# A fused three-layer decoder: the last block's small operations, three bias rows and the order of both ends

## The chip, the cores and the metric

One core of a Trainium2 chip runs the whole kernel. The metric is the device time of one execution in microseconds (us), the median of several. The engines work side by side, each through its own queue of instructions, and meet through semaphores: TensorE (PE; its loads of stationary operands are shown as PEld), VectorE (DVE), ScalarE (ACT), GpSimd (POOL), and the queue SP that issues the transfers.

## The reference

The input `x` is 128 x 64 rows of 128 features (8192 tokens), `ctx` has the same shape. Three layers follow each other, each with a residual and a layer norm.

1. Attention with random features: queries and keys of two heads of 64 go through 128 features exp(z - max z), a causal sum over the 64 positions of a sequence gives numerator and denominator, the output product and a layer norm with gamma and beta follow, and then an MLP (128 to 512 to 128, relu).
2. Retention: queries from the first layer's result, keys and values from `ctx`, rotated by sines and cosines of the position, scores times a decay mask, times the values.
3. A gated recurrent cell. It runs over the 128 sequences one after another, with a state of 64 x 128: forget and input gates (sigmoids) and a candidate (tanh) from x and the state, c = f c + i g. What comes out is tanh(x Wo + c_final Uo + bo): every token's output needs the state after the last of the 128 steps.

```
def step(c, xt):
    ft = sigmoid(xt @ wf.T + c @ uf.T + bf)
    it = sigmoid(xt @ wi.T + c @ ui.T + bi)
    gt = tanh(xt @ wc.T + c @ uc.T + bc)
    return ft * c + it * gt, None
h = tanh(einsum('tbi,oi->tbo', x, wo) + c_final @ uo.T + bo)
```

## The kernel before

The tokens are cut into 32 blocks (`NB`) of 256 (`BT`), four sequences each, so one block holds four steps of the cell. Everything of one block is some thirty small functions on PE and as many on the other engines; each is named after what it makes and takes the block's number. A product in float32 is three passes of rounded parts (`three`, L409 to L411): low times high, high times low, high times high. So each activation is kept as a high part (`x1_high`, `x2_high`, on ACT) and a low part, the difference (`x1_low` L2982, `x2_low` L2994, on POOL). POOL can't take the difference from the matmul's result as it lies, so ACT first copies it (`keep_x1T`, `keep_x2T` L1525) and POOL subtracts from the copy. `turned_queries` (POOL, L2926) adds the cosine part `q_c` and the sine part `q_s`; `variance_u`, `variance_s1`, `variance_s2` (POOL) add epsilon to a variance, `root_...` raises it to -1/2.

The work is pipelined over blocks. In one turn PE does the features of block i, the attention of i-1, the MLP of i-2 and i-3, the retention of i-3 and i-4 and the cell of i-4 and i-5. The order of the calls is written out by hand for each engine, and each engine runs its list strictly in that order. It has three parts: a start written call by call, a loop over i = 6 to 26 (21 turns) with the function `body(i)`, and an end written call by call that finishes blocks 22 to 31 and then runs out on the cell. SP has such a list of loads too (`load_ctx` L302, `load_xT` L308, `load_x_mlp` L314, `load_x_attn` L322); each waits until its buffer is free.

The names that the change and the prediction touch. On PE: `second_layer0` (L531) and `second_layer1` (L541), the MLP's second product; `step0` to `step3` (`gate_matmul`, L416), the products of the state with the gates' weights, `_cand` and `_gates`; `gates_of_x_lo` (L724) and `gates_of_x` (L737), the gates' part from x2; `turn_u`, `turn_x1`, `turn_x2` (L423), transposes; `project_z` and `project_vqk` (three passes of 512 columns); `keys`, `queries`, `retention_scores` (L553); `attend0` and `attend1` (L656, L664); `retained_values` (L672); `keep_warm` (L405), products whose result nobody reads. On ACT: `keep_keys` (three copies, L1452 and L1454), `keep_rv` (L1505), the tanh operations of each step. On DVE: `add_retained` (L2073), `cell_in`, `cell_keep` and `cell_state` of each step, the statistics and normalisations, `add_mlp` (L2277).

At the end the output is made in units of two or four tiles of 128 tokens. `tokens(n)` (L430) is x2 Wo of unit n; its bias row is added by a product with a row of ones (L478, L484 and L490 for units 0, 1 and 2, inside `tokens0` to `tokens2`). After step 3 of block 31 the last state goes into units 0 to 2 directly (`state_direct`, L508 to L518), and for the units from 3 on `state_sum` makes state times Uo plus the bias once; DVE splits it into a high and a low part, and `state_part(n)` (L1277) adds both. Then ACT takes tanh (L1943), DVE adds the residual and makes statistics, POOL the roots (L3218 to L3225), ACT and others scale (L1955), and SP stores.

Of the kernel before, what the change touches and what calls it, by code (L numbers as in the profile page):

```python
# [54 lines left out]
def program(nc, x_rows, x_cols, ctx_cols, weights, out_bias, consts, out):  # L55
# [19 lines left out]
    with ExitStack() as ctx:  # L75
# [132 lines left out]
        def gate(g, k):  # L208
# [16 lines left out]
         cand2_mm, gates2_mm, cand3_mm, gates3_mm, omega0_mm, omega1_mm, value_w0_mm, beta_mm) = (  # L225
# [4 lines left out]
                             "cand2_mm", "gates2_mm", "cand3_mm", "gates3_mm", "omega0_mm", "omega1_mm",  # L230
                             "value_w0_mm", "beta_mm"))
# [5 lines left out]
         tanh_f3_a, qk_hi_a, omega_hi0_a, omega_hi1_a, value_hi_a, w1_hi) = (  # L237
# [5 lines left out]
                             "tanh_c3_a", "tanh_i3_a", "tanh_f3_a", "qk_hi_a", "omega_hi0_a", "omega_hi1_a",  # L243
                             "value_hi_a", "w1_hi"))
# [6 lines left out]
         cell_keep3_v, state3_v, omega_lo0_v, value_lo_v, state_0, warm_v) = (  # L251
# [7 lines left out]
                             "omega_lo0_v", "value_lo_v", "state_0", "warm_v"))  # L259
# [20 lines left out]
        def _(sp):  # L280
# [68 lines left out]
            load_x_attn(24)  # L349
            load_xT(25)  # L350
            load_ctx(22)
            load_ctx(23)
            load_xT(26)
            load_x_mlp(24)
            load_x_attn(25)
            load_xT(27)
            load_x_mlp(25)
            load_ctx(24)
            load_x_mlp(26)
            load_x_attn(26)  # L360
            load_xT(28)
            load_x_attn(27)
            load_ctx(25)
            load_x_mlp(27)
            load_xT(29)
            load_x_attn(28)
# [6 lines left out]
            load_ctx(28)  # L373
            load_x_mlp(29)
            load_x_attn(30)
            load_x_attn(31)
            load_ctx(29)
# [20 lines left out]
        def _(pe):  # L398
# [43 lines left out]
            def omega_product0():  # L442

                r = slice(0 * DH, 1 * DH)
                pe.matmul(OMEGA[0][:, 0:P], w("aq_T")[r, :], w("omega_T")[r, :], start=True, stop=True)
                mm = pe.matmul(OMEGA[0][:, P:2 * P], w("ak_T")[r, :], w("omega_T")[r, :], start=True, stop=True)
                mm.then_inc(omega0_mm, 1)

            def omega_product1():

                pe.wait_ge(omega_in, 16)
# [3 lines left out]
                mm.then_inc(omega1_mm, 1)  # L455

            def value_product0():

                r = slice(0 * DH, 1 * DH)
                pe.matmul(VALUE_W[0][:, 0:P], w("av_T")[r, :], w("ao")[r, :], start=True, stop=True).then_inc(value_w0_mm, 1)  # L460

            def value_product1():

                pe.wait_ge(front_in, 16)
                r = slice(1 * DH, 2 * DH)
                pe.matmul(VALUE_W[1][:, 0:P], w("av_T")[r, :], w("ao")[r, :], start=True, stop=True)
# [7 lines left out]
            def tokens0():  # L474

                pe.wait_ge(bo_in, 16)
                tokens(0)
                pe.matmul(tiles(OUT_Z[0], 0), ones_row[:], each_tile(bo_row[:], 0), start=False, stop=False, skip_group_check=True)  # L478

            def tokens1():  # L480

                pe.wait_ge(bo_in, 16)
                tokens(1)
                pe.matmul(tiles(OUT_Z[1], 1), ones_row[:], each_tile(bo_row[:], 1), start=False, stop=False, skip_group_check=True)  # L484

            def tokens2():

                pe.wait_ge(bo_in, 16)
                tokens(2)
                pe.matmul(tiles(OUT_Z[2], 2), ones_row[:], each_tile(bo_row[:], 2), start=False, stop=False, skip_group_check=True)  # L490
# [5 lines left out]
            def tokens4():  # L496

                tokens(4)

# [191 lines left out]
            def project_z1(b):  # L691

                if first(b):
                    pe.wait_ge(omega_lo0_v, 1)
# [23 lines left out]
            def gates_of_x_lo(b):  # L718

                pe.wait_ge(x2hi_a, b + 1)  # L720
# [19 lines left out]
            def step0_cand(b):  # L740

                if first(b):
                    pe.wait_ge(state_0, 1)
# [7 lines left out]
            def body(i):  # L751

                pe.wait_ge(qc_v, i - 3)
                pe.wait_ge(qs_v, i - 3)
# [42 lines left out]
            keep_warm(GATE[:, 0:4 * P], 4)  # L797
# [2490 lines left out]
```

## Time and profile before

| what | value |
| --- | --- |
| median of 3 runs | 529.64 us (529.53 to 529.98) |
| the profiled execution, its own time | 528.74 us |
| its span, first to last instruction | 527.0 us |
| PE busy | 506.0 us (96% of the span), 6172 matmuls |
| DVE busy | 448.8 us (85%), 1851 instructions |
| ACT busy | 440.1 us (84%), 1392 |
| POOL busy | 322.4 us (61%), 586 |
| mean granted TensorE clock | 0.991 of 2.4 GHz |

A row of the timeline gives the start in us from the span's first instruction, the length in us, the engine, the line, the operation, output and inputs with their shapes, and how many instructions of one kind in a row were put together; a bracket at its end gives the idle time of the engine ahead of it and what ended it. Ends of matmuls are modelled and run over the start of the next one, so the distance between two starts tells more than a length. DMA issues of SP stand as SPq.

### The profile page before, as it was taken

To read this page: it belongs to the slowest core of one execution; us is meant where nothing else is said; L and a number is where in the kernel's file an instruction comes from. 1 tells how busy PE (TensorE), PEld (TensorE's weight loads), DVE (VectorE), ACT (ScalarE), POOL (GpSimd) and SP (SyncE) were. 2 spreads that over 40 slices of the span, in tenths; PEclk is the share of its full clock that TensorE was granted. 3 is DMA by queue.
4 is the path that set the end of the run, shared out by engine and by line. 5 is a ranking of instruction groups with operands and counts; after the bars stand their busy time and mean duration, and the time that the engine had idled before them with its cause. 6 is when DMAs were issued, how large, how long until landed. Compare 5 with 4: busy or idle time off the path is not lost.

```text
span 527.0 us, 18007 instructions
## 1 busy us (share of the span) xinstructions
PE 506.0 (96%) x6172; PEld 446.7 (85%) x6172; DVE 448.8 (85%) x1851; ACT 440.1 (84%) x1392; POOL 322.4 (61%) x586
## 2 busy tenths in 40 slices
PE   8999999999999999999999999999999999999990
PEld 5778889999999999999999999999888888876780
DVE  3669899989999999998999998998888899864697
ACT  4687889999998998999999899998888888753597
POOL 1247576667666666666666666765656666671386
PEclk9999999999999999999999999999999999999996
DMA  5101111110111111111011111110111101100034
GB/s 199 52 22 42 42 43 42 41 39 23 39 40 40 40 40 40 40 40 35 25 39 40 40 40 40 30 45 25 52 42 42 33 11 34 32 2 2 18 143 160
DMA packets 21643, 23.60 MB, mean 45 GB/s; under 512 B 2401, under 2 KB 19426, under 8 KB 21474
## 3 DMA queue, kind: packets, MB, share of 16 engines
q1 hardware_dynamic: 21602, 23.08, 14.1%
q8 instruction: 22, 0.36, 0.3%
q14 instruction: 19, 0.16, 0.1%
HBM read 18.88 MB, written 4.19 MB: 44 GB/s over the span
## 4 chain that ended last, share of the span: by engine, by line
PE 81%; ACT 8%; DVE 5%; issue 1%; DMA 1%; POOL 1%; SPq 0%; POOLq 0%; DVEq 0%
PE gate_banks L416 9%; PE bank L409 8%; PE bank L411 7%; PE bank L410 7%; PE banks L531 5%; PE banks L541 5%; PE gate_banks L737 4%; PE banks L656 3%; PE bank L423 3%; PE bank L578 3%; PE bank L585 3%; PE banks L664 3%; PE bank L592 3%; ACT x_all L1955 2%; PE bank L672 2%; PE banks L423 2%
## 5 line engine op out<-in xcount | busy, mean ns | idle before, releaser
L416 PE MATMUL gate_banks<-state,gate_u 128*64 128x64 f32 x1536 | 69.9, 225 | 1.1 <-DVE state L2120 0.8
L416 PEld LDWEIGHTS gate_banks<-state,gate_u 128*64 128x64 f32 x1536 | 57.2, 137 | 10.7 <-DVE state L2120 1.9
L409 PE MATMUL bank<-sw_hi,x_lo 128*128 128x512 f32 x128 | 56.7, 443 | 0.0
L410 PE MATMUL bank<-sw_lo,x_hi 128*128 128x512 f32 x128 | 50.7, 396 | 0.0
L411 PE MATMUL bank<-sw_hi,x_hi 128*128 128x512 f32 x128 | 50.7, 396 | 0.0
L2994 POOL TENSOR_TENSOR x_lo<-x2T_all,x_hi 128x256 fp32r<-128x256 f32 x32 | 23.6, 738 | 24.5 <-ACT x_hi L1338 24.5
L1344 ACT ACTIVATE hidden<-bank,b_beta 128x256 f32<-128x256 f32 x64 | 26.8, 472 | 12.3 <-PE bank L411 12.3
L2936 POOL TENSOR_TENSOR x_lo<-xT,x_hi 128x256 fp32r<-128x256 f32 x32 | 23.4, 732 | 20.1 <-ACT x_hi L1370 20.1
L2982 POOL TENSOR_TENSOR x_lo<-x1T,x_hi 128x256 fp32r<-128x256 f32 x32 | 23.3, 728 | 20.3 <-ACT x_hi L1493 14.7
L531 PE MATMUL banks<-wts,hidden 128*64 128x128 f32 x512 | 33.7, 274 | 0.4 <-DVE q_c L2210 0.4
L541 PE MATMUL banks<-wts,hidden 128*64 128x128 f32 x512 | 33.4, 273 | 0.0
L2965 POOL TENSOR_TENSOR ve<-mv,ln_eps 128x2 f32<-128x2 f32 x32 | 6.3, 196 | 42.3 <-DVE mv L1993 42.3
L3005 POOL TENSOR_TENSOR ve<-mv,ln_eps 128x2 f32<-128x2 f32 x32 | 6.2, 195 | 42.2 <-DVE mv L1993 42.2
L1987 DVE BATCH_NORM_STATS2 st<-banks 128x6 f32<-128x128 f32 x128 | 31.0, 283 | 0.4
L411 PEld LDWEIGHTS bank<-sw_hi,x_hi 128*128 128x128 f32 x128 | 24.2, 189 | 5.7
L541 PEld LDWEIGHTS banks<-wts,hidden 128*64 128x64 f32 x512 | 29.0, 137 | 0.0
L531 PEld LDWEIGHTS banks<-wts,hidden 128*64 128x64 f32 x512 | 27.5, 137 | 1.3 <-DVE q_c L2210 0.8
L2203 DVE TENSOR_TENSOR q_s<-banks,con 64x256 f32<-64x256 f32 x64 | 27.0, 422 | 1.8 <-PE banks L411 0.4
L1461 ACT ACTIVATE hidden<-banks,b_beta 128x256 f32<-128x256 f32 x64 | 26.8, 471 | 1.9 <-PE banks L411 1.2
L409 PEld LDWEIGHTS bank<-sw_hi,x_lo 128*128 128x128 f32 x128 | 24.3, 190 | 3.7 <-ACT hidden L1344 0.7
L423 PE MATMUL bank<-con,x 128*128 128x128 f32 x128 | 26.4, 287 | 0.7 <-DVE x L1999 0.5
L2931 POOL TENSOR_TENSOR ctx_lo<-ctxT,ctx_hi 128x256 fp32r<-128x256 f32 x32 | 23.3, 728 | 3.7 <-ACT ctx_hi L1363 3.7
(229 smaller groups left out, 1960.7 us busy)
## 6 DMA issues: line engine op xcount, KB each, us to landing
xT<-x_cols SPq DMA_DIRECT2D x32, 128.0 KB, 2.1
x_mlp<-x_rows SPq DMA_DIRECT2D x32, 128.0 KB, 2.1
x_attn<-x_rows SPq DMA_DIRECT2D x32, 128.0 KB, 2.1
ctxT<-ctx_cols SPq DMA_DIRECT2D x32, 128.0 KB, 2.1
out<-x_all SPq DMA_DIRECT2D x14, 256.0 KB, 2.0
wts<-weights SPq DMA_DIRECT2D x1, 1285.0 KB, 7.2
out<-x_all SPq DMA_DIRECT2D x4, 128.0 KB, 1.7
con<-consts SPq DMA_DIRECT2D x1, 320.0 KB, 4.6
```

The lines of the kernel that those rows point to most:

```text
L409: pe.matmul(dst, lhs_lo, rhs_hi, start=start, stop=False, skip_group_check=not start)
L410: pe.matmul(dst, lhs_hi, rhs_lo, start=False, stop=False, skip_group_check=not start)
L411: return pe.matmul(dst, lhs_hi, rhs_hi, start=False, stop=True, skip_group_check=not start)
L416: mm = pe.matmul(gate(g, k)[half, :], gate_u[:, g, half], state[:], start=False, stop=True, skip_group_check=True)
L423: mm = pe.transpose(dst[:, t * P:(t + 1) * P], src[:, t, :], ident)
L531: mm = pe.matmul(Y[half, t * P:(t + 1) * P], hidden[:, f, t * P:(t + 1) * P][:, half], w("w2")[:, f * P:(f + 1) * P], start=(f == 0 and t ...
L541: mm = pe.matmul(Y[half, t * P:(t + 1) * P], hidden[:, f, t * P:(t + 1) * P][:, half], w("w2")[:, f * P:(f + 1) * P], start=(f == 0 and t ...
L1344: ins = act.activation(hidden[:, f, :], HID[f // 2][:, (f % 2) * BT:(f % 2 + 1) * BT], ACT.Relu, bias=b1[:, f:f + 1])
L1461: ins = act.activation(hidden[:, f, :], HID[f // 2][:, (f % 2) * BT:(f % 2 + 1) * BT], ACT.Relu, bias=b1[:, f:f + 1])
L1987: ins = dve.bn_stats(st[n][:, t, :], src[t] if isinstance(src, list) else src[:, t, :])
L2203: ins = dve.tensor_tensor(q_s[to, :].rearrange(three_dims, s=STEPS), Q[of, 0:BT].rearrange(three_dims, s=STEPS), turned("q_sin")[of], ALU. ...
L2994: pool.tensor_tensor(x2_lo[:], x2T_all[:, bass.ds(b * BT, BT)], x2_hi[:].bitcast(F32), ALU.subtract).then_inc(x2lo_p, 1)
```

## The change

On five engines the lists of calls are changed; the loop bodies keep their order.

- Block 31 alone: the low parts of x1 and x2, the sum of the turned queries and the three additions of epsilon go from POOL to DVE. The low parts are taken from the matmul's result itself, without the copy by ACT; `keep_x1T(31)` goes, and `x2_high(31)` stands ahead of `keep_x2T(31)`.
- The bias rows of units 0 to 2 become calls of their own, and they and `tokens0` to `tokens4` are placed anew.
- In the loop PE loses the wait on `qs_v`, DVE's `normalise_s2` the wait on `x2all_p`; `add_mlp` gains one on `xb_p`.
- The written-out start and end are reordered on all engines (the diff has some 600 moved lines). In the start 28 `keep_warm` products become 22.

New functions on DVE, and the wait on ACT:

```diff
+            def last_x1_low():
+                dve.wait_ge(x1hi_a, NB)
+                dve.tensor_tensor(x1_lo[:], X1_T[:, 0:BT], x1_hi[:].bitcast(F32), ALU.subtract).then_inc(x1lo_p, 1)
+            def last_x2_low():
+                dve.wait_ge(x2hi_a, NB)
+                dve.tensor_tensor(x2_lo[:], X2_T[:, 0:BT], x2_hi[:].bitcast(F32), ALU.subtract).then_inc(x2lo_p, 1)
+            def last_turned_queries():
+                dve.wait_ge(qc_v, NB)
+                dve.tensor_tensor(qT[:], q_c[:], q_s[:], ALU.add).then_inc(qT_p, 1)
+            def last_variance_s2():
+                dve.wait_ge(s2mv_v, NB)
+                dve.tensor_tensor(ve[2][:], mv[2][:, :, 1], ln_eps[:, 1, 0:T], ALU.add).then_inc(s2ve_p, 1)
...
             def keep_x2T(b):
+                if last_block(b):
+                    act.wait_ge(x2lo_p, NB)
                 act.wait_ge(x2_T, b + 1)
```

Bias rows on PE (units 1 and 2 likewise):

```diff
             def tokens0():
-                pe.wait_ge(bo_in, 16)
                 tokens(0)
+            def out_bias0():
+                pe.wait_ge(bo_in, 16)
                 pe.matmul(tiles(OUT_Z[0], 0), ones_row[:], each_tile(bo_row[:], 0), start=False, stop=False, skip_group_check=True)
```

PE, start, around the second layer of block 0 (its other three keep_warm calls go from 8, 7 and 2 to 7, 6 and 1):

```diff
             second_layer0(0)
             second_layer1(0)
-            keep_warm(GATE[:, 0:4 * P], 3)
+            turn_features1(2)
             turn_u(1)
-            turn_features1(2)
+            keys(0)
             turn_features0(2)
-            keys(0)
+            project_z1(3)
             first_layer0(1)
             attention_scores0(2)
             attention_scores1(2)
+            pe.wait_ge(k_a, 1)
+            turn_x1(0)
             project_vqk1(3)
             attend0(2)
             pe.wait_ge(relu01_a, 2)
             attend1(2)
-            turn_x1(0)
             retained_values(0)
-            project_z1(3)
```

DVE, start (cut):

```diff
             z_bias_of0(0)
+            rk_low()
+            z_top1(1)
+            state_first()
             mask_scores(0)
-            first_layer_low()
-            z_top1(1)
...
             mask_scores(2)
+            z_top1(3)
+            gate_bias()
             denominators(2)
...
             second_head1(2)
-            z_top1(3)
+            sum_squares1(3)
             u_stats(2)
-            sum_squares1(3)
-            u_moments(2)
             query_sin(0)
             query_cos(0)
```

PE, end, the turn of block 26 (the other four written-out turns are changed in the same manner):

```diff
             second_layer0(26)
             second_layer1(26)
+            pe.wait_ge(bias0_v, 29)
+            retention_scores(25)
             step1_cand(24)
             step1_gates(24)
-            pe.wait_ge(bias0_v, 29)
-            retention_scores(25)
...
             attention_scores0(28)
+            attention_scores1(28)
             step2_cand(24)
-            attention_scores1(28)
             step2_gates(24)
-            project_vqk1(29)
-            attend0(28)
             pe.wait_ge(k_a, 27)
             turn_x1(26)
+            project_vqk1(29)
+            pe.wait_ge(aw_v, 29)
+            retained_values(26)
+            attend0(28)
             pe.wait_ge(relu01_a, 28)
             attend1(28)
-            retained_values(26)
-            pe.wait_ge(x2_v, 26)
-            project_z1(29)
-            pe.wait_ge(x1hi_a, 27)
-            turn_x2(25)
             step3_cand(24)
             step3_gates(24)
+            pe.wait_ge(x1T_a, 27)
+            turn_x2(25)
             pe.wait_ge(rv_a, 27)
             first_layer1(27)
+            project_z1(29)
```

SP, end (cut):

```diff
             load_ctx(26)
+            load_xT(30)
+            load_ctx(27)
             load_x_attn(29)
-            load_xT(30)
+            load_ctx(28)
             load_x_mlp(28)
-            load_ctx(27)
             load_xT(31)
```

The run-out, on PE from the second layer of block 31:

```diff
             second_layer0(31)
+            retention_scores(30)
             second_layer1(31)
-            retention_scores(30)
             step1_cand(29)
             step1_gates(29)
-            pe.wait_ge(relu23_a, NB)
-            keep_warm(bank[2][:], 1)
             retention_output(30)
             keys(31)
-            keep_warm(bank[2][:], 2)
+            pe.wait_ge(relu23_a, NB)
+            keep_warm(bank[2][:], 3)
...
             step0_cand(31)
             step0_gates(31)
-            tokens4()
-            keep_warm(bank[2][:], 2)
+            keep_warm(bank[2][:], 6)
             step1_cand(31)
             step1_gates(31)
             tokens2()
+            tokens0()
+            keep_warm(bank[2][:], 1)
             step2_cand(31)
             step2_gates(31)
-            tokens1()
-            keep_warm(bank[2][:], 2)
+            out_bias0()
+            out_bias2()
             step3_cand(31)
             step3_gates(31)
-            tokens0()
+            tokens1()
+            out_bias1()
             out_bias_row()
             state_direct0()
             state_direct1()
             state_direct2()
             state_sum()
             tokens3()
+            tokens4()
```

The run-out, on ACT and then on DVE:

```diff
             keep_keys(30)
-            keep_rv(30)
             tanh_in2(28)
             tanh_cand2(28)
             tanh_forget2(28)
+            keep_rv(30)
...
+            x2_high(31)
             keep_x2T(31)
-            x2_high(31)
```

```diff
             query_cos(31)
+            last_turned_queries()
             cell_in0(30)
...
             cell_in1(30)
-            add_retained(31)
             cell_keep1(30)
             cell_state1(30)
+            add_retained(31)
             s2_stats(31)
             s2_moments(31)
+            last_variance_s2()
...
             cell_state3(30)
+            last_x2_low()
             cell_in0(31)
```

## Rows read from the trace of the kernel before

**Rows 1.** Busy time by stretch: length; busy of PE, PEld, DVE, ACT, POOL; clock, DMA.

```profile
0.00:70.60 70.60, 67.33 (x626) 54.21 (x626) 50.59 (x193) 51.19 (x153) 30.63 (x58) 1.00 0.23 70
70.60:366.00 295.40, 295.33 (x3891) 269.81 (x3891) 268.21 (x1094) 267.28 (x860) 194.36 (x337) 1.00 0.13 38
366.00:439.20 73.20, 72.79 (x927) 64.05 (x923) 64.95 (x262) 61.88 (x204) 46.44 (x82) 1.00 0.13 38
439.20:491.70 52.50, 49.98 (x600) 40.10 (x596) 34.05 (x141) 31.18 (x108) 25.95 (x45) 1.00 0.03 10
491.70:527.00 35.30, 20.52 (x143) 18.48 (x142) 30.98 (x163) 28.52 (x69) 25.00 (x66) 0.87 0.33 120
```

**Rows 2.** Timeline of PE, starts of `second_layer0`: start, length, engine, line, operation.

```profile
365.83 1.05 PE L531 MATMUL banks<-wts,hidden 128*64 128x128 f32 x16
...
380.46 1.04 PE L531 MATMUL banks<-wts,hidden 128*64 128x128 f32 x16
...
394.61 1.05 PE L531 MATMUL banks<-wts,hidden 128*64 128x128 f32 x16
...
409.36 1.05 PE L531 MATMUL banks<-wts,hidden 128*64 128x128 f32 x16
...
439.24 1.09 PE L531 MATMUL banks<-wts,hidden 128*64 128x128 f32 x16
```

**Rows 3.** Timeline of PE and DVE in the start; in brackets idle time, releaser.

```profile
32.34 0.97 PE L405 MATMUL gate_banks<-warm 128*128 128x512 f32 x3
...
43.07 1.09 PE L531 MATMUL banks<-wts,hidden 128*64 128x128 f32 x16 [0.41 <-DVE q_c L2210]
...
63.82 0.23 DVE L2109 SCALAR_TENSOR_TENSOR gain<-gate_banks,cand 128x64 f32<-128x64 f32 x1 [0.74 <-ACT cand L1468]
```

**Rows 4.** Timeline of the SP queue and of ACT, 404 to 412 us.

```profile
405.73 0.43 SPq L302 DMA_DIRECT2D ctxT<-ctx_cols  x1
...
408.31 0.42 ACT L1363 ACTIVATE ctx_hi<-ctxT 128x256 fp32r<-128x256 f32 x1 [0.63 <-DMA ctxT<-ctx_cols]
```

**Rows 5.** Timelines of ACT, DVE and POOL in the run-out.

```profile
456.76 0.38 ACT L1505 ACTIVATE rv_tok<-bank 128x256 f32<-128x256 f32 x1
457.04 0.29 ACT L1473 ACTIVATE gate_banks<-gate_banks,gate_b 128x64 f32<-128x64 f32 x1
...
466.70 0.77 ACT L1454 ACTIVATE k_two<-bank 64x256 f32<-64x256 f32 x2
...
475.95 0.43 DVE L2073 TENSOR_TENSOR bank<-bank,x 128x256 f32<-128x256 f32 x1
...
480.63 0.22 DVE L2185 SCALAR_TENSOR_TENSOR state<-gate_banks,gain 128x64 f32<-128x64 f32 x1
...
480.92 0.73 POOL L2994 TENSOR_TENSOR x_lo<-x2T_all,x_hi 128x256 fp32r<-128x256 f32 x1 [1.10 <-ACT x_hi L1338]
```

**Rows 6.** Timelines of PE and DVE around the state's last steps.

```profile
486.25 1.12 PE L490 MATMUL banks<-bo_row,ones_row 1*128 1x512 f32 x2
487.30 0.57 PE L416 MATMUL gate_banks<-state,gate_u 128*64 128x64 f32 x12
487.80 0.71 PE L430 MATMUL bank<-wts,x2T_all 128*128 128x128 f32 x4
488.44 0.69 PE L484 MATMUL bank<-bo_row,ones_row 1*128 1x256 f32 x2
...
489.72 0.57 PE L416 MATMUL gate_banks<-state,gate_u 128*64 128x64 f32 x12
...
493.75 1.06 PE L430 MATMUL banks<-wts,x2T_all 128*128 128x128 f32 x8
...
488.89 0.23 DVE L2120 SCALAR_TENSOR_TENSOR state<-gate_banks,gain 128x64 f32<-128x64 f32 x1
```

**Rows 7.** Timeline of DVE: a product of two SBUF tensors, and idle time.

```profile
49.37 1.15 DVE L1979 SCALAR_TENSOR_TENSOR sw_lo<-wts,sw_hi 128x256 fp32r<-128x256 f32 x2
...
473.63 0.22 DVE L2256 SCALAR_TENSOR_TENSOR gain<-gate_banks,cand 128x64 f32<-128x64 f32 x1 [1.46 <-ACT gate_banks L1388]
```

More of the change, by code:

```diff
@@ L498, in tokens4, with out_bias1, out_bias2 @@
                 tokens(4)
+            def out_bias0():
+                pe.wait_ge(bo_in, 16)
+                pe.matmul(tiles(OUT_Z[0], 0), ones_row[:], each_tile(bo_row[:], 0), start=False, stop=False, skip_group_check=True)
+            def out_bias1():
+                pe.wait_ge(bo_in, 16)
+                pe.matmul(tiles(OUT_Z[1], 1), ones_row[:], each_tile(bo_row[:], 1), start=False, stop=False, skip_group_check=True)
+            def out_bias2():
+                pe.wait_ge(bo_in, 16)
+                pe.matmul(tiles(OUT_Z[2], 2), ones_row[:], each_tile(bo_row[:], 2), start=False, stop=False, skip_group_check=True)
             def out_bias_row():
@@ L718, in gates_of_x_lo @@
             def gates_of_x_lo(b):
+                if first(b):
+                    pe.wait_ge(gate_w_lo_v, 1)
                 pe.wait_ge(x2hi_a, b + 1)
@@ L1124, in _ @@
             attention_scores1(30)
-            project_vqk1(31)
             pe.wait_ge(k_a, 29)
             turn_x1(28)
+            project_vqk1(31)
+            pe.wait_ge(aw_v, 31)
+            retained_values(28)
             attend0(30)
@@ L1228, in _ @@
             step3_gates(29)
-            pe.wait_ge(x1hi_a, 32)
+            keep_warm(bank[2][:], 2)
+            pe.wait_ge(x1lo_p, 32)
             turn_x2(30)
+            retained_values(31)
+            queries(31)
+            gates_of_x_lo(30)
             keep_warm(bank[2][:], 1)
-            queries(31)
-            keep_warm(bank[2][:], 1)
-            gates_of_x_lo(30)
             gates_of_x(30)
@@ L1242, in _ @@
             retention_output(31)
-            keep_warm(bank[2][:], 4)
+            keep_warm(bank[2][:], 3)
             step2_cand(30)
@@ L1865, in _ @@
             keep_x2T(28)
-            keep_rv(29)
             tanh_cand3(27)
             tanh_in3(27)
+            keep_rv(29)
             tanh_forget3(27)
+            ctx_high(30)
             relu23(30)
-            tanh_cand0(28)
             tanh_in0(28)
             tanh_forget0(28)
-            ctx_high(30)
+            tanh_cand0(28)
             tanh_cand1(28)
@@ L1903, in _ @@
             tanh_forget2(29)
-            keep_rv(31)
-            keep_x1T(31)
             x1_high(31)
@@ L1911, in _ @@
             x2_high(30)
+            keep_rv(31)
             tanh_cand0(30)
@@ L2460, in _ @@
             z_top1(4)
-            state_first()
             u_moments(3)
+            query_cos(1)
             z_max1(4)
-            gate_bias()
             z_bias_of1(4)
             query_sin(1)
-            query_cos(1)
             z_top0(4)
             sum_squares0(4)
+            cell_in0(0)
             z_max0(4)
             z_bias_of0(4)
-            cell_in0(0)
             cell_keep0(0)
@@ L2740, in _ @@
             s2_stats(28)
+            cell_state1(27)
             s2_moments(28)
-            cell_state1(27)
             normalise_s1(29)
@@ L2804, in _ @@
             normalise_s2(30)
+            last_x1_low()
             cell_keep3(29)
```

779 lines of the change are left out of this document (383 added, 396 removed).

## Prediction

> **What bounds the kernel now.** I read the stages first (busy time by stretch), then the timeline of PE, then the chain of waits in the two ends. [Rows 1] cut the span into five stretches: the written-out start (0 to 70.6 us), the loop's 21 turns, five written-out turns (366.0 to 439.2), the run-out on the state's recurrence (to 491.7), and the output stage. In the loop PE is busy 295.33 of 295.40 us: PE sets its pace, 295.40 / 21 = 14.07 us a turn. The granted clock is 1.00 everywhere but in the output stage (0.87). The profiled execution took 528.74 us: a span of 527.0 and 1.74 around it; the median shown is 529.64, so 0.90 is added to what I work out in the profile's time.
>
> [Rows 2] are the starts of `second_layer0` for blocks 24, 25, 26, 27 and 29: turns of 14.63, 14.15, 14.75 and (two of them) 29.88 us. Together 73.41 against 5 x 14.07 = 70.35: the written-out turns lose 3.1 us though PE waits little (busy 72.79 of 73.20 [rows 1]). What differs is the order. Matmuls with a 64-row stationary (steps, second layer, scores, attend, retained values) and those with 128 rows alternate; I counted how often a turn goes over to the 64-row kind: 4 times in the loop's body, and 5, 4, 6, 5, 5 times in the turns from 24 to 28. The turn with 4 took 14.15, those with 5 and 6 took 14.63 and 14.75: some 0.2 to 0.5 us a change.
>
> **The change part by part.**
>
> A. *Start.* Three `keep_warm` products at 32.34 go (0.97 us for three [rows 3]), and `project_z1(3)` moves up into the stretch they filled; DVE drops `z_top1(3)` from in front of the query operations, so the 0.41 us that PE idles for `q_c` at 43.07 [rows 3] goes too. At most 0.97 + 0.41 = 1.38 us earlier at the second layer of block 1. Three keep_warms fewer elsewhere stand where PE waited anyway: nothing. What reaches the loop: DVE has 0.74 us of slack at 63.82 [rows 3], waiting for ACT, and is the one in a hurry after it; `gate_bias`, `state_first` and `state_two` move from this stretch to where DVE idles earlier. I take 0.8: the slack is the room in which an earlier PE and ACT can show. Bounds: -1.4 (all of the 1.38), +0.3 (`state_first` and `z_top1(1)` now in front of `mask_scores(0)`, with nothing gained).
>
> B. *Loop.* Two waits go and one comes, `add_mlp` on `xb_p`, for data that the loop's POOL, 194.36 of 295.40 us busy [rows 1], makes a turn ahead. The order stays: 0, bounds -0.2 and +0.2. If `xb_p` were late, DVE's statistics and the layer norm would be queued behind it.
>
> C. *Five written-out turns.* In the new order every one of them goes over to the 64-row kind 4 times: 25 become 20. At the measured 14.15 they would take 70.75, 2.66 less than 73.41. Beside that SP loads ctx(27) two places earlier: it is now issued at 405.73 behind x_mlp, and ACT waits 0.63 for it at 408.31 [rows 4], with `tanh_cand0` of the state's step behind it; x_attn and x_mlp, which it passes, move one transfer later (0.43 each on SP's queue), and `add_mlp` needs them a turn on. I don't take all: one turn is one case, DVE and ACT, 64.95 and 61.88 us busy of 73.20 [rows 1], would be at the loop's 90%, and `turn_x1` now stands ahead of `project_vqk1`, whose three passes covered `keep_keys`. I take two thirds: -1.8. Bounds: -2.7, and +0.5 (waits of 0.1 a turn in new places, nothing gained).
>
> D. *Run-out.* The state's chain sets the time here, so what stands in it counts in full [rows 5].
> 1. `keep_rv(30)` goes behind the tanh operations of step 2 of block 28. It held the first of them from 456.76 to 457.04: -0.28.
> 2. `keys(31)` moves ahead of the wait for the last hidden layer and of one keep_warm. `keep_keys(31)` runs on ACT to 466.70 + 0.77 = 467.47, and the tanh operations of step 2 of block 29 are queued behind it. It comes earlier by one keep_warm (0.97 / 3): -0.3.
> 3. `add_retained(31)` (0.43 at 475.95) goes behind `cell_state1(30)`: -0.35; but it, the statistics and the new `last_variance_s2` now run into the next step's DVE work, +0.2. Sum -0.15.
> 4. Low part of x2 of block 31. Now ACT copies x2T, then makes x2_hi, and POOL subtracts from 480.92 to 481.65. Afterwards x2_hi is first and DVE subtracts straight behind `cell_state3(30)`: 480.63 + 0.22 + 0.43 (the price of the nearest row, `add_retained`) = 481.28. -0.37. Bounds: -0.6, and 0 if the DVE operation waits for x2_hi as POOL did.
> 5. Bias rows [rows 6]. Between steps 2 and 3 of block 31 (487.30 to 489.72, 2.42 us) PE now runs step (0.50 to 487.80), tokens1 (0.64 to 488.44), then its bias product and two keep_warms. The state is there at 488.89 + 0.23 = 489.12, 0.6 before step 3. Afterwards step 0.50, `out_bias0` (0.69, the row of unit 1's) and `out_bias2` (1.05, from 486.25 to 487.30) make 2.24, still later than the state: -0.2. Ahead of step 2 tokens0 and one keep_warm (0.64 + 0.32) stand in place of that 1.05: -0.1. `tokens1`, `out_bias1` and the row after step 3 are what tokens0, its bias and the row were: 0. `tokens4` after step 0 gives way to keep_warms of like length: 0.
>
> `last_x1_low`, the epsilons and `last_turned_queries` feed block 31's queries and retention, which end ahead of where the state needs them: 0, from -0.2 to +0.4. Sum of D: -1.4, bounds -2.0 and -0.4.
>
> `last_turned_queries` reads two tensors of SBUF on DVE. The only like rows are slow: `gate_w_low`, 1.15 us for two, while POOL multiplied beside it [rows 7]. DVE stands idle 1.46 us ahead of `cell_in0(30)` at 473.63, where the new operation goes: 0.43 fits, so would 0.82.
> The Trainium skill says in "SBUF — State Buffer", section "SBUF: two separate sides", that a DVE operation with two SBUF inputs and a GpSimd operation that reads SBUF lock each other out of a shared pair of ports for a whole instruction. The slow rows agree with it. By it the operation would start up to one POOL operation later (0.73 by the row of `x_lo`) and the sum would be some 0.1 worse, -3.7.
>
> E. *Output stage.* `tokens4` (eight passes like `tokens3`, 1.06 us with its modelled end at 493.75 [rows 6]) now stands between `tokens3` and the first `state_part`. That is the stretch in which PE waited for DVE to split the sum (PE is busy for 20.52 us of these 35.30 [rows 1]), so most is covered: +0.2, bounds 0 and +0.8. Everything after is bound by ACT and DVE and moves with it.
>
> Sum: -0.8 + 0 - 1.8 - 1.4 + 0.2 = -3.8. 528.74 - 3.8 = 524.9 in the profile's time, with 0.90 for the median 525.8 us.
>
> **Rivals.**
>
> (a) *The ends move, nothing reaches the loop or leaves the turns.* DVE and ACT, not PE's order, hold the start and the five turns; only D and E stay: -1.2, 528.4 us. For it: DVE is in a hurry from 63.82 on, and ACT 85% busy in the turns. Against it: PE's idle time in the turns is 0.4 us of 73.2, and the turn with four changes was the shortest.
>
> (b) *Slower: `turn_x1` waits for `keep_keys`.* In turns 24 to 27 and for block 0 `turn_x1` now stands ahead of `project_vqk1`, and the PE queue behind it (projection, attend, step 3) stands still until three ACT operations (the last two 0.77 [rows 5]) are through. The price is at most what `project_vqk1` covered, three passes like the 0.97 of three keep_warms [rows 3] less their overlap, 0.8, five times: 4.0. With A, D and E (-2.0) that leaves +2.0: 531.6 us. It is slower by over 0.2% once the wait is above some 0.6 each time ((1.06 + 2.0) / 5). Against it: scores, step 2 and the first layer's first half still lie between keys and `turn_x1`.
>
> (c) *The clock.* With 28 keep_warms of the start cut to 22, TensorE falls to the lower level (1.2 of 2.4 GHz) after 32 us. If half of a stretch of 10 us ran at half rate it would cost 5 us: 530.8 with the rest as forecast. Against it: PE work, not idling, takes the place of three of them, and the granted clock is 1.00 throughout until the output stage [rows 1].
> The Trainium skill, "TensorE: Matmul & The Clock Gate", section "What's actually happening", has the slow level as the default and activity as what lifts it; by that rule, cutting filler is a risk. The row of the output stage, where PE has least to do, agrees: 0.87.
>
> **How the numbers follow.** Forecast 0.66, with its own range 523.9 to 527.4; (a) 0.20, 527.4 to 529.3; (b) 0.08, (c) 0.06. A measurement of this kernel tells about 0.2% (1.06 us) from no change, so faster means below 528.6. Faster: 0.66 and over half of (a), 0.77. Same: the rest of (a) and a third of (b) and (c), 0.13. Slower: what is left of (b) and (c), 0.10. Range 523.9 to 529.2: below it the case that every term meets its lower bound (sum -6.3, 523.3), above it most of (b) and (c).
>
> **What would show it.** A: the loop's first `second_layer0` near 69.8 instead of 70.6. B: 14.07 a turn. C: turns from 14.1 to 14.4, and no ACT wait for ctx(27); for (b) an idle time of PE before `turn_x1`, released by `k_two`. D: gates of block 31 some 1.1 earlier against the end of the turns, direct state products 1.4 earlier. E: `state_part` starting 0.2 later behind `tokens3`. The prediction is wrong if the turns stay above 14.6, or if PE or ACT waits turn up at the reordered places in the start.

## The result: 526.9 us, 0.4% faster

The changed kernel took 526.90 us (median of 10 runs, 526.35 to 528.92), the kernel before 529.54 in the same batch: a ratio of 0.9961, 95% interval 0.9948 to 0.9974. A second batch gave 527.52 against 529.58, ratio 0.9965, 0.9950 to 0.9980. The forecast was 525.8, with 523.9 to 529.2. The profiled execution took 526.35 us, the shortest of the ten, with a span of 524.5.

Busy time by stretch of the changed kernel, cut at the same events as [rows 1] (the second layer of blocks 3, 24 and 29 and the first direct state product); columns as there:

```profile
0.00:71.98 71.98, 67.91 (x620) 54.43 (x622) 51.11 (x193) 51.03 (x152) 30.14 (x57) 1.00 0.22 69
71.98:367.15 295.17, 295.17 (x3891) 269.60 (x3889) 267.84 (x1094) 266.81 (x862) 195.02 (x338) 1.00 0.13 38
367.15:438.25 71.10, 71.02 (x931) 63.18 (x929) 64.40 (x261) 61.32 (x207) 47.63 (x84) 1.00 0.13 37
438.25:489.03 50.78, 49.65 (x596) 39.72 (x593) 35.53 (x149) 30.96 (x105) 22.64 (x39) 1.00 0.03 10
489.03:524.50 35.47, 21.18 (x151) 19.30 (x150) 31.01 (x163) 28.54 (x69) 25.02 (x66) 0.86 0.33 119
```

Stretch by stretch against the kernel before (70.62, 295.21, 73.41, 52.47, 35.29 us, cut at the same events): the start is 1.36 *longer*, the loop the same (-0.04), the five turns 2.31 shorter, the run-out 1.69 shorter, the output stage 0.18 longer. Together -2.5 of the span. The start was forecast at -0.8, the turns at -1.8, the run-out at -1.4, the output at +0.2.

The starts of `second_layer0` (now line 540) for blocks 24, 25, 26, 27 and 29, PE's timeline, which answer to [rows 2]:

```profile
367.15 1.05 PE L540 MATMUL banks<-wts,hidden 128*64 128x128 f32 x16
...
381.18 1.04 PE L540 MATMUL banks<-wts,hidden 128*64 128x128 f32 x16
...
395.52 1.04 PE L540 MATMUL banks<-wts,hidden 128*64 128x128 f32 x16
...
409.69 1.05 PE L540 MATMUL banks<-wts,hidden 128*64 128x128 f32 x16
...
438.25 1.04 PE L540 MATMUL banks<-wts,hidden 128*64 128x128 f32 x16
```

The turns take 14.03, 14.34, 14.17 and (two) 28.56 us; before 14.63, 14.15, 14.75 and 29.88.

The start's loss lies in its first 13 us. PE's timeline of the kernel before shows it, with some of the twelve passes of the first projections and the first filler (`keep_warm`) behind them:

```profile
8.45 0.63 PE L411 MATMUL bank<-sw_hi,x_hi 128*128 128x512 f32 x1
...
8.87 0.45 PE L409 MATMUL bank<-sw_hi,x_lo 128*128 128x512 f32 x1
...
9.16 0.39 PE L410 MATMUL bank<-sw_lo,x_hi 128*128 128x512 f32 x1
...
11.03 1.32 PE L405 MATMUL gate_banks<-warm 128*128 128x512 f32 x5
```

and of the changed kernel:

```profile
9.09 0.63 PE L409 MATMUL bank<-sw_hi,x_lo 128*128 128x512 f32 x1
...
12.07 0.61 PE L410 MATMUL bank<-sw_lo,x_hi 128*128 128x512 f32 x1
...
12.50 0.42 PE L411 MATMUL bank<-sw_hi,x_hi 128*128 128x512 f32 x1
...
12.76 1.76 PE L405 MATMUL gate_banks<-warm 128*128 128x512 f32 x7
```

The same passes on the same data are 0.43 us apart at first, and 0.235 later: TensorE's lower and higher level (the column of the granted clock shows 1.00 there all along, and doesn't tell it). In the kernel before the first short distance is the one that begins at 8.87, in the changed one that at 12.50. The projections end 1.73 us later, 0.21 of it since the weights landed later. From that point to the loop's entry the changed kernel is 0.37 us *faster* (59.22 against 59.59). Two waits of PE stand in its start that the kernel before doesn't have:

```profile
25.87 0.44 PE L423 MATMUL banks<-con,u_n 128*128 128x128 f32 x2 [0.56 <-DVE u_n L2008]
...
41.45 0.38 PE L409 MATMUL bank<-n_hi,sw_lo 128*128 128x256 f32 x1 [0.48 <-ACT rv_tok L1513]
```

Rows of the changed run-out and of its last steps, in order of time (ACT, POOL, PE, DVE, then PE), which answer to [rows 5, 6]:

```profile
469.15 0.38 ACT L1346 ACTIVATE x_hi<-bank 128x256 fp32r<-128x256 f32 x1
...
469.67 0.74 POOL L3037 TENSOR_TENSOR x_lo<-x2T_all,x_hi 128x256 fp32r<-128x256 f32 x1 [1.93 <-ACT x_hi L1346]
...
470.46 0.62 PE L748 MATMUL gate_banks<-x_lo,sw_hi 128*128 128x256 f32 x3
...
479.25 0.41 DVE L2088 TENSOR_TENSOR x_lo<-bank,x_hi 128x256 fp32r<-128x256 f32 x1
...
484.65 0.48 PE L405 MATMUL bank<-warm 128*128 128x512 f32 x1
...
485.06 0.57 PE L416 MATMUL gate_banks<-state,gate_u 128*64 128x64 f32 x12
...
485.56 0.69 PE L497 MATMUL bank<-bo_row,ones_row 1*128 1x256 f32 x2
...
487.05 0.57 PE L416 MATMUL gate_banks<-state,gate_u 128*64 128x64 f32 x12
...
489.03 0.70 PE L517 MATMUL bank<-out_u,state 128*128 128x256 f32 x2
```

`last_x2_low` (479.25) follows the state of block 30 at once, as planned. For block 30 itself nothing changed in kind: high part behind the copy (469.15), GpSimd's difference (469.67), and the gates wait for it (470.46). Behind step 2 (485.06) there are two bias products, then step 3 after 1.99 us where it was 2.42.

### The profile page after: what moved, and what is told of

Its sections match the earlier page's. It is cut to its first block, busy times and chain, and to the rows that moved or that the text cites. A ratio compares the mean times of both kernels' runs of the same rounds, so it can differ in the third digit from the quotient of the medians.

```text
span 524.5 us, 17992 instructions
## 1 busy us (share of the span) xinstructions
PE 504.9 (96%) x6170; PEld 446.2 (85%) x6170; DVE 449.9 (86%) x1857; ACT 438.7 (84%) x1391; POOL 320.4 (61%) x580
## 4 chain that ended last, share of the span: by engine, by line
PE 88%; ACT 5%; DVE 3%; POOL 1%; DMA 1%; issue 1%; POOLq 0%; SPq 0%; DVEq 0%; ACTq 0%
PE gate_banks L416 9%; PE bank L409 9%; PE bank L410 8%; PE bank L411 8%; PE banks L540 5%; PE banks L550 5%; PE gate_banks L748 4%; PE bank L423 4%; PE banks L665 3%; PE bank L601 3%; PE banks L673 3%; PE bank L594 3%; PE bank L587 3%; PE bank L681 3%; ACT x_all L1964 2%; PE banks L409 2%
## 5 line engine op out<-in xcount | busy, mean ns | idle before, releaser
L2971 POOL TENSOR_TENSOR qT<-q_c,q_s 128x256 f32<-128x256 f32 x31 | 22.5, 726 | 6.5 <-DVE q_c L2248 4.1
```

## The experiments

In what follows run-out means from the second layer of block 29 to the first direct state product, and a step's place is counted from the same second layer.

**One end at a time.** The start of the change alone, with the loop's waits as before; then its end alone, with DVE's waits in the loop as in the change and PE's wait on `qs_v` kept.

> Only the written-out start and its few waits are taken from the change; loop order, written-out turns, run-out and output stage are those of before. Theory (the start's new order is worth a little, and the later loop entry of the changed kernel's profile comes from TensorE's clock rising later, which has nothing to do with the order): from the end of the twelve first projections to the second layer of block 3 it takes 59.2 us as in the changed kernel, against 59.6 before; time 0.4 us under before, some 529.1 us. Rival (the new order itself makes the entry 1.4 us later): time 1.4 us over before, 530.9 us. Both expect the five turns at 73.4 us.

Measured: 529.54 us against 529.74, ratio 0.9995 (0.9973 to 1.0016). From the projections' end to the second layer of block 3 it took 59.24, five turns 73.49, run-out 52.51. The interval reaches from -1.4 to +0.8 us, so the rival's +1.4 is out, and a gain of 0.4 and none can't be told apart.

> Only the written-out end is taken from the change (PE, ACT, DVE, POOL and SP lists behind the loop, the operations of block 31 on VectorE, the bias rows as products of their own); the start is that of before. Theory: five turns 71.1 us, run-out from the second layer of block 29 to the direct state products 50.8, output stage 35.5, as in the changed kernel; with the start of before some 3.8 us under before, 525.7 us, and 0.4 over the changed kernel where the clock rises equally early. Rival (start and end need each other, the turns' gain hangs on the state in which the start leaves the engines): five turns over 72 us and a time at or over that of the changed kernel, 526.9 us.

Measured: 527.41, ratio 0.9949 (0.9926 to 0.9973), 12 runs from 523.9 to 529.5. Five turns 71.13, run-out 50.83: the gain is that of the end, and it doesn't need the new start. The output stage took 37.14 us instead of 35.3, which neither theory had. The windows of its profile there:

```profile
486.00:489.00 3.00, 3.00 (x23) 2.06 (x22) 1.06 (x5) 0.81 (x3) 0.00 (x0) 0.92 0.00 0
489.00:492.00 3.00, 3.00 (x6) 1.74 (x6) 1.23 (x4) 0.74 (x2) 0.00 (x0) 0.51 0.00 0
492.00:498.00 6.00, 6.00 (x46) 5.62 (x45) 5.19 (x28) 3.32 (x7) 3.91 (x12) 1.00 0.08 25
```

PE is busy throughout, and the granted clock is 0.51 from 489 to 492 us. PE's timeline of the same kernel at that place:

```profile
485.63 1.02 PE L507 MATMUL banks<-bo_row,ones_row 1*128 1x512 f32 x2
...
487.07 0.71 PE L430 MATMUL bank<-wts,x2T_all 128*128 128x128 f32 x4
...
488.56 1.22 PE L517 MATMUL bank<-out_u,state 128*128 128x256 f32 x2
...
490.43 1.77 PE L527 MATMUL banks<-out_u,state 128*128 128x512 f32 x2
```

The direct products run at half rate: the pair of 512 columns at 490.43 takes 1.77 us, in the changed kernel's first profile 1.02. What stood ahead of the fall, from step 2 on: state steps, one-row bias products and a tokens product of four passes, no filler. The same products stood there in the changed kernel's first profile, and the clock stayed at 1.00.

**What a change of kind costs PE.**

```diff
                 project_vqk1(i)
+                attend0(i - 1)
                 pe.wait_ge(k_a, i - 2)
                 turn_x1(i - 3)
-                attend0(i - 1)
```

> The changed kernel with one call of the loop's body moved on PE: turn_x1 stands between attend0 and attend1, so each of the 21 turns goes over from the 64-row to the 128-row products and back once more; no other engine is touched. Theory (a change of kind costs PE 0.2 to 0.3 us, and that is what the written-out turns lost): a turn takes 14.25 to 14.35 instead of 14.05 us, the kernel 4 to 6 us more. Rival (the written-out turns lost their time to waits on other engines): a turn stays within 0.1 of 14.05 us.

Measured: 14.347 us a turn against 14.046, 531.69 us in a single run. (What the text calls a 64-row stationary stands in the rows as `128*64`: 128 rows and 64 columns, with a result of 64 rows.) PE's timeline, two second layers and the split between them:

```profile
343.80 1.04 PE L540 MATMUL banks<-wts,hidden 128*64 128x128 f32 x16
...
351.42 0.44 PE L423 MATMUL bank<-con,x 128*128 128x128 f32 x2
...
351.79 0.66 PE L673 MATMUL banks<-values,attn_w 128*64 128x129 f32 x8
...
358.14 1.05 PE L540 MATMUL banks<-wts,hidden 128*64 128x128 f32 x16
```

The turn is 0.30 us longer with PE busy to the end and not one waiting instruction in the loop. One more change between the two kinds and back costs 0.30 us at this place; at that price five fewer in the written-out turns make 1.5 of the 2.3. Not all of a turn goes by this count: the turn of block 25 has three changes before and after, and took 14.15 and then 14.34.

**The low part of x2 of block 31 back on GpSimd.**

```diff
-            x2_high(31)
             keep_x2T(31)
+            x2_high(31)
...
             cell_state3(30)
-            last_x2_low()
...
             keep_x2(31)
+            x2_low(31)
```

> The changed kernel with one part undone: the low part of x2 of block 31 is made by GpSimd from ScalarE's copy again, behind keep_x2T and x2_high. Theory (this path sets when the gates of block 31 start): gates of block 31 start 0.4 us later against the second layer of block 29, 42.1 instead of 41.7 us behind it, and all steps behind them move with it: run-out 51.2 instead of 50.8. Rival (the gates wait for the state of block 30 or for PE's own queue): no difference over 0.1 us.

Measured: step 0 of block 31 at 43.08 instead of 42.46, run-out 51.41 instead of 50.78: 0.6, more than expected. In this single run (528.25 us) the clock fell as in ends_only, and the output stage took 37.20. PE's timeline, the gates of block 31, idle 0.26 and released by GpSimd's difference:

```profile
480.07 0.62 PE L748 MATMUL gate_banks<-x_lo,sw_hi 128*128 128x256 f32 x3 [0.26 <-POOL x_lo L3034]
```

**The bias rows as before.**

```diff
             tokens2()
-            tokens0()
-            keep_warm(bank[2][:], 1)
+            out_bias2()
...
-            out_bias0()
-            out_bias2()
+            tokens1()
+            out_bias1()
+            keep_warm(bank[2][:], 2)
...
-            tokens1()
-            out_bias1()
+            tokens0()
+            out_bias0()
             out_bias_row()
```

> The changed kernel with the bias rows and tokens0 to tokens2 placed as before (tokens2 and its bias ahead of step 2, tokens1, its bias and two keep_warms ahead of step 3, tokens0 and its bias behind it); tokens4 stays behind tokens3. Theory: step 2 and step 3 of block 31 start 0.35 and 0.8 us later against the second layer of block 29 (47.2 and 49.6 us behind it instead of 46.8 and 48.8), run-out 51.6 instead of 50.8; the granted clock stays at 1.00 from 480 to 510 us in every profile, since a full product stands between the one-row bias products. Rival (the fall of the clock at the run-out's end has to do with the fewer keep_warms earlier in it): 51.6 too, but the clock still falls near 488 us in some executions, and the times spread over 3 us as those of the end alone do.

Measured: step 2 of block 31 at 47.19, step 3 at 49.61, run-out 51.60, all as expected. In the profile the clock stayed at 1.00 from 468 to 513 us and the output stage took 35.42. But two of the ten runs have mean clocks of 0.984 and 0.986, and of 94 runs of the kernel before beside these experiments none is under 0.988: the rival, that the clock falls with the old bias rows too, isn't excluded. And the median is 526.26 us (10 runs, ratio 0.9937, 0.9915 to 0.9959): with 0.8 us *more* run-out it isn't slower than the changed kernel.

**Nearly the same products dealt out otherwise** (six fillers in these gaps instead of seven).

```diff
             step0_gates(31)
-            keep_warm(bank[2][:], 6)
+            tokens2()
+            keep_warm(bank[2][:], 2)
...
-            tokens2()
+            out_bias2()
             tokens0()
...
             out_bias0()
-            out_bias2()
+            tokens1()
+            keep_warm(bank[2][:], 1)
...
-            tokens1()
             out_bias1()
+            keep_warm(bank[2][:], 2)
             out_bias_row()
```

> The changed kernel with the same products in the run-out's last gaps, dealt out otherwise: tokens2 and two keep_warms behind step 0, its bias row and tokens0 behind step 1, unit 0's bias row, tokens1 and a keep_warm behind step 2, unit 1's bias row and two keep_warms behind step 3. Theory (the one-row bias products in a row are what the clock falls behind in some executions, 1.7 us each time in the output stage): run-out 50.8 as in the changed kernel, output stage 35.4 in every profile, mean clock not under 0.988, median 0.5 to 1 us under the changed kernel's 526.9. Rival (the fall comes from elsewhere): no difference from the changed kernel, and mean clocks of 0.982 as in the end alone.

Measured: 526.10 us (9 runs, 523.8 to 526.9), ratio 0.9929 (0.9905 to 0.9952), no mean clock under 0.988, output stage 35.46. The interval just overlaps the changed kernel's (0.9948 to 0.9974). The run-out was 51.18, not 50.8: the stretch behind step 1, which now holds a bias product, is 0.16 longer, and the one behind step 3, with two keep_warms, 0.22. Windows as above:

```profile
486.00:489.00 3.00, 3.00 (x24) 1.87 (x24) 1.10 (x5) 0.81 (x3) 0.00 (x0) 1.00 0.00 0
489.00:492.00 3.00, 3.00 (x18) 2.42 (x19) 1.92 (x10) 1.32 (x3) 0.26 (x2) 1.00 0.00 0
492.00:498.00 6.00, 6.00 (x46) 5.58 (x45) 5.79 (x29) 4.11 (x10) 4.98 (x14) 1.00 0.13 43
```

**The clock's rise.**

```diff
             omega_product1()
+            keep_warm(GATE[:, 0:4 * P], 3)
             value_product0()
```

> The changed kernel with three keep_warms between the omega and the value products, in the 1.2 to 1.4 us in which PE waits for the weights. Theory (the clock's rise at 8.9 to 12.5 us differs between executions because PE idles ahead of it): the first projections run at full rate from the first or the fourth on, they end by 11.2 us (11.0 to 12.8 in the profiles so far), and the median is 0.5 to 1.2 us under the changed kernel's. Rival (the moment of the rise is set by something that the added products don't touch): the projections still end anywhere from 11.0 to 12.8 us, no difference in time.

Measured: 525.82 us (11 runs, 523.6 to 529.4), ratio 0.9937 (0.9910 to 0.9964). The filler, the first projection pass and the first filler behind the passes, PE's timeline:

```profile
4.62 1.26 PE L405 MATMUL gate_banks<-warm 128*128 128x512 f32 x3
...
7.30 0.39 PE L409 MATMUL bank<-sw_hi,x_lo 128*128 128x512 f32 x1
...
10.10 1.09 PE L405 MATMUL gate_banks<-warm 128*128 128x512 f32 x4
```

The projections run at full rate from the first pass, end at 10.10, and the loop is entered at 69.44 us. The clock fell at the end of this execution (output stage 37.12). The median is 1.1 under the changed kernel's, as expected, but the ratios overlap.

**x2 of block 30 on VectorE too** (beside the edit of spread).

```diff
             turn_x2(30)
-            retained_values(31)
             queries(31)
             gates_of_x_lo(30)
-            keep_warm(bank[2][:], 1)
             gates_of_x(30)
             step0_cand(30)
             step0_gates(30)
-            keep_warm(bank[2][:], 2)
+            retained_values(31)
...
             cell_state3(29)
+            last_x2_low(30)
```

> The kernel with the bias rows dealt out as in spread, and the low part of x2 made on VectorE from the matmul's result for block 30 too, with x2_high(30) ahead of the copy; retained_values(31) goes behind step 0 of block 30 and one keep_warm ahead of turn_x2(30) goes. Theory (copy, high part and GpSimd's difference, 468.9 to 470.4 in the changed kernel, hold the gates of block 30): step 0 of block 30 starts 0.8 us earlier against the second layer of block 29 (32.3 instead of 33.1), and at least half of it is left at the gates of block 31: run-out 50.2 to 50.4 instead of 50.8. Rival (the retention of block 31 is late next and takes it all back): gates and steps of block 31 unmoved, run-out 50.8.

Measured: step 0 of block 30 at 32.39 instead of 33.11, as expected; step 1 at 35.33 instead of 35.31, run-out 51.18, as in spread. The time was 525.77 us (10 runs, ratio 0.9944, 0.9917 to 0.9972), one of them 531.04 with a mean clock of 0.979. What took the gain back, PE's gates, then ACT, then PE's step 1:

```profile
469.63 0.51 PE L748 MATMUL gate_banks<-x_lo,sw_hi 128*128 128x256 f32 x3
...
471.48 0.38 ACT L1514 ACTIVATE rv_tok<-bank 128x256 f32<-128x256 f32 x1 [1.60 <-PE bank L681]
...
471.76 0.31 ACT L1392 ACTIVATE cand<-gate_banks,gate_b 128x64 f32<-128x64 f32 x1
...
473.36 0.57 PE L416 MATMUL gate_banks<-state,gate_u 128*64 128x64 f32 x12 [0.83 <-DVE state L2306]
```

ScalarE stands 1.60 us for `retained_values(31)`, which I had moved, with the tanh of step 0 queued behind `keep_rv(31)`.

**Versions.**

> The changed kernel once more, beside the two versions that follow. Theory (two things that differ between executions, the clock's rise in the first 13 us and its fall near 488 us, spread its times): its stages come out as in the first profile (five turns 71.1, run-out 50.8), its times over some 3 us, with some mean clocks at 0.982 to 0.987. Rival (the spread of the first runs was chance): all within 0.5 us of 526.9.

Measured: 527.52 us, 12 runs from 526.5 to 528.7, with mean clocks of 0.982 to 0.990; the five turns 71.17 and the run-out 50.81, as in the first profile, but the output stage 37.16, in which the clock fell to 0.51 from 489 to 492 us. The mean clock of this execution was 0.988, so the mean doesn't tell every fall.

> The changed kernel with three keep_warms between the omega and the value products, and the bias rows dealt out as in spread, less one keep_warm ahead of step 2 and one behind step 3. Theory: projections end by 10.3 us, loop entry 69.5, run-out 50.6, output stage 35.5 with the clock at 1.00, 523.6 us. Rival (fewer keep_warms let the clock fall again): output stage 37.1 and 525.3 us.

Measured: 526.21 us (523.5 to 528.6), ratio 0.9943 (0.9918 to 0.9968). The projections end at 10.14, but the run-out is 50.78 and the output stage 37.08: the rival. The bias rows stand here as in spread; only two fillers are missing.

```diff
             x2_high(30)
             keep_x2T(30)
-            keep_rv(31)
             tanh_cand0(30)
             tanh_in0(30)
             tanh_forget0(30)
+            keep_rv(31)
```

> best1 with the low part of x2 of block 30 on VectorE as in x2_two, and keep_rv(31) on ScalarE behind the tanh operations of step 0 of block 30, in front of which it stood there. Theory (in x2_two the 0.7 us won at step 0 of block 30 were lost since ScalarE did keep_rv(31), which waits for retained_values(31), first): step 1 of block 30 starts at 34.5 us behind the second layer of block 29 instead of 35.3, and run-out is 50.0, 523.0 us. Rival (the retention of block 31, its additions on VectorE and its layer norm are late next): gates of block 31 still at 41.6 us and the time of best1.

Measured: 527.65 us (523.4 to 529.2), ratio 0.9949 (0.9926 to 0.9972). Step 1 of block 30 at 34.38, gates and step 0 of block 31 earlier by 0.92 (41.54), step 2 at 45.79 instead of 46.81: the chain does come a whole microsecond earlier. Then the clock goes, in 9 of 12 runs by their mean clock (0.984 or less). Windows of its profile:

```profile
480.00:483.00 3.00, 3.00 (x32) 1.97 (x32) 0.68 (x3) 1.23 (x5) 0.00 (x0) 1.00 0.00 0
483.00:486.00 3.00, 3.00 (x21) 1.96 (x19) 0.84 (x4) 1.22 (x5) 0.00 (x0) 0.63 0.00 0
486.00:489.00 3.00, 3.00 (x8) 1.68 (x7) 0.59 (x3) 0.06 (x1) 0.00 (x0) 0.50 0.00 0
```

Run-out 51.52, output stage 38.47. It has five fillers fewer in the run-out than best1, and its chain runs a microsecond earlier; which of the two brings the earlier fall isn't shown.

> The changed kernel with the two edits that each did what was expected of them alone: three keep_warms between the omega and the value products (early_warm), and the bias rows dealt out as in spread with all its keep_warms; nothing else. Theory (the two are independent, the first takes some 1.5 us from the start, the second keeps the clock up behind the run-out for 0.4 us of run-out): loop entry 69.5, run-out 51.2, output stage 35.5 with the clock at 1.00, median 524.5 us, no mean clock under 0.987. Rival (what keeps the clock up at the end is not the order of the bias rows but where the execution as a whole lies in time, and the earlier start shifts it back into the fall): output stage over 37 us and mean clocks of 0.982 and less in some executions, median 526 us.

Measured: 526.01 us (6 runs, 524.0 to 526.3), ratio 0.9912 (0.9887 to 0.9938): the lowest ratio of all, clear of the changed kernel's, not clear of spread's. Run-out 51.18, output 35.50, no mean clock under 0.988. But the start missed (loop entry 71.41), so the rival, that an earlier start brings the fall back, wasn't tested. PE's timeline with the same three fillers as early_warm,

```profile
4.62 1.65 PE L405 MATMUL gate_banks<-warm 128*128 128x512 f32 x3
...
10.50 0.63 PE L409 MATMUL bank<-sw_hi,x_lo 128*128 128x512 f32 x1
...
10.93 0.45 PE L410 MATMUL bank<-sw_lo,x_hi 128*128 128x512 f32 x1
...
12.14 1.08 PE L405 MATMUL gate_banks<-warm 128*128 128x512 f32 x4
```

and the passes stay 0.43 apart until 10.93. With the three added products the clock was up ahead of the projections in three profiles (early_warm, best1, best2) and not in the fourth; without them in none of ten.

## Why the prediction came out as it did

The total was inside the range and on the right side, at two thirds of the forecast gain, and in part by luck: in the profile the start missed by 2.2, and turns and run-out gave 0.8 more than forecast. Its steps:

- *Five turns (-1.8, measured -2.31).* Right, and in the main by the mechanism named: of the 2.31, PE's own busy time makes 1.98 and waits 0.33. The price of a change of kind, put at 0.2 to 0.5, is 0.30 in loop_split. That is 1.5; the other 0.5 of busy time isn't traced to a cause. My counts were one too high throughout, since a turn begins inside a stretch of that kind (3 in the loop, not 4; 20 in the five turns before, 15 after); the differences stand. ACT no longer waits for ctx, and PE not at all. Rivals (a) and (b) fall: no PE wait ahead of `turn_x1`.
- *Run-out (-1.4, measured -1.69).* `keep_rv` -0.27 and `keys` -0.32 came at steps 3 of blocks 28 and 29, as forecast (-0.28, -0.3). Of these 0.59 only 0.28 reached the gates of block 30: the step that failed is the silent one behind points 1 and 2, that what the steps gain arrives. Copy, high part and GpSimd's difference for block 30 came next, as x2_two shows. Of the 0.28 another 0.12 was gone by step 1 of block 30; `add_retained` brought 0.32 at step 2 (0.15 forecast), x2 of block 31 0.33 at its gates (0.37). Bias rows: -0.81 instead of -0.3, and old_bias shows the 0.8. The terms were mis-sized: a tokens product of four passes behind another takes 0.36, not 0.64, and the two bias products 1.49 with the gap behind them, not 1.74. `last_turned_queries` took 0.42 at 471.35, right behind `query_cos`: no delay shows.
- *Output stage (+0.2, measured +0.18)* where the clock stays up.
- *Start (-0.8, measured +1.36).* Wrong in the profile, in sign. The order is worth -0.37 (start_only: 59.24 from the projections' end, like the changed kernel's 59.22; ten of the twelve profiles with the new start have 59.10 to 59.36, the others 59.60 and 59.98). The second layer of block 1 follows that of block 0 after 11.56 us instead of 12.62: three keep_warms and the wait for `q_c` are gone, but PE now waits 0.48 for `keep_rv`'s copy. And the step that failed is the "nothing" for the stretch ahead: `u_n` comes 0.50 later from the projections' end, PE waits 0.56 for it, and 0.19 more is lost behind. Such waits were the prediction's own sign of being wrong here. The rest, +1.73, is the clock's rise and the weights' landing. In two profiles of the old start the projections ended at 11.03 and 11.83, in eight of the new one without added products at 11.35 to 12.76.
- *The clock (rival c, 0.06, put into the start's fillers).* The place was wrong and the chance too small; and the 1.00 that the prediction held against it stands in that column also while the first passes run at half rate. What was placed in the last gaps goes with the fall. Of the profiles with the changed placing the clock fell near 488 us in four of six (not in the first one, nor in loop_split; in ends_only, x2_pool, early_warm and again); with the placing of before in none of three (before, start_only, old_bias), dealt out with six fillers in none of three (spread, x2_two, best3), with four in both (best1, best2). Each fall cost 1.7 us of output stage, in best2 3.0. The runs don't separate what carries it: the one-row products, the lack of full ones among them, or the time at which they come. best1 and best2 have the bias rows of spread, fewer fillers, and a loop entry 1.2 to 1.8 earlier than spread's. Nor is the placing all of it: mean clocks under 0.988, which none of 94 runs of the kernel before had, also turn up in two of ten runs of old_bias and one of ten of x2_two, and in none of fifteen of spread and best3. So point 5 of the run-out, "-0.3", was a gain of 0.8 that is paid back with 1.7 in some of the executions. The profiled one had no fall, and there the missing third of the forecast is the start's alone.

The Trainium skill, "TensorE: Matmul & The Clock Gate", section "What's actually happening", says that the slow level is the default and activity lifts it; these profiles agree, with passes 0.43 us apart at first and 0.235 later. In ends_only a PE whose busy time, by its modelled ends, is 3.00 of 3.00 us stands at 0.51 all the same.

What stays open: why the rise falls anywhere between 8.9 and 12.5 us with the same twelve passes, and whether the new order has a part in it; two profiles against eight don't say, and the times of start_only (0.9973 to 1.0016) allow for 1.4 us less to 0.8 more. Open too is what decides whether the clock falls at the end: the same kernel does both.

## What to carry to other kernels

Where PE is the bound, count how often its order goes from one shape of stationary to the other: in this loop one more return trip cost 0.30 us with no wait in the profile. Judge a reordering of the run-out by the granted clock behind it as well as by the chain: here it fell behind products of one row and small steps while PE was busy. With six fillers dealt out among them it stayed up in three profiles of three, with four and an earlier start it fell in both, so a busy PE is no proof that fillers can go. A gain on a serial chain is real only at the next place where something else is due; look there for the copy that is still in the way.

## What the runs showed that was not expected

The start's spread is mostly the clock's: the same twelve passes end between 11.0 and 12.8 us, and at 10.1 where the clock was up ahead of them. And a half-rate stretch may hide behind a busy share of 100%: from 489 to 492 us of the changed end, PE was busy 3.00 of 3.00 us at a granted clock of 0.51, and the output stage took 37.1 instead of 35.4 us.
